# A DeltaNet block and a top-2 expert block on one core: a third of the expert slots at half width, routing and experts in one program block, inverse rows taken straight from their lanes

## The chip, the cores and the metric

The kernel runs on one core of one Trainium2 chip. The metric is the device time of one execution in microseconds; each figure is the median of several runs. TensorE (PE), VectorE (DVE), ScalarE (ACT), GpSimd (POOL) and SyncE (SP) each run an instruction stream of their own and meet by semaphores.

## The reference, cut to what matters

The input has 8 images of 192 channels and 16 x 16 places, so 2048 tokens. The first half is a chunked delta rule (12 heads of 16, chunks of 16 tokens); the second routes each token to 2 of 8 experts.

```python
def step(S, inp):                        # one chunk of 16 tokens, per image and head
    qi, ki, vi, bi = inp
    kk = einsum('bhid,bhjd->bhij', ki, ki)
    T = eye + where(strict, bi[..., :, None] * kk, 0.0)
    rhs = bi[..., None] * (vi - einsum('bhcd,bhde->bhce', ki, S))
    U = solve_triangular(T, rhs, lower=True)
    qk = einsum('bhid,bhjd->bhij', qi, ki)
    O = einsum('bhcd,bhde->bhce', qi, S) + einsum('bhij,bhje->bhie', where(incl, qk, 0.0), U)
    return S + einsum('bhcd,bhce->bhde', ki, U), O

x = x + conv(_ln_c(x))                   # conv: q, k, v, beta; the scan over 16 chunks; Wo; its own residual
t = tokens(x)
scores = _ln_t(t) @ gate_w.T + gate_b    # 8 experts, top 2, softmax over the two
for j in range(E):
    h = gelu(xf @ w_fc[j].T + b_fc[j])   # 192 -> 768
    out = out + comb[:, j:j + 1] * (h @ w_proj[j].T + b_proj[j])
t = t + xf + out                         # up to how the residuals are folded
```

## The kernel before, in words

The tokens stand in 16 tiles of 128 (8 chunks of 16 tokens each, one of each image). There are four stages, each a program block that all engines leave together.

**Mix** (eight batches of two tiles). It normalizes, projects to q, k, v and beta, and writes k, v, q, the masked q-k products (`d_pt`) and the masked k-k products (`d_n`) of every tile to DRAM. The triangular system of each chunk and head is inverted once. Its 16 x 16 products are laid out in lanes: one partition has one chunk of one image for 6 of the 12 heads (`load_lanes`), so that 128 partitions hold half of all chunks. GpSimd eliminates column by column (`eliminate`, lines 188 and 193, 15 pairs of operations of 90 to 384 elements a partition): for the first eight tiles during batches 4 to 7 of the mix (`lane_n`, `lane_m`; semaphore `s_inv`), for the last eight during the first five steps of the scan (`last_n`, `last_m`; `last_inv`).

The scan needs the inverse of a tile with its 128 tokens on the partitions, so the lanes change layout through DRAM: `store_lanes` (line 165) writes 64 lanes of 16 x 384 bytes per DMA to `d_mt`, and `load_inverse` (line 170) reads one tile of it, 128 x 768 bytes. The first half is stored by SP as the last thing of the mix; SP waits for it (`first_st`) as the first thing of the scan block and loads tiles 0 and 1. Behind them it loads the lanes of the second half, and then the tiles' data.

**Scan** (16 steps, one tile each). SP's queue is in order; in step `c` it loads k, v and q of tile `c+3` (when the buffers of two tiles before are free), the q-k products of `c+2` (after `o_done` of `c+1`) and the inverse of `c+4` into one of two `mtc` buffers (`inverse_in`, after `mb_done` of `c+2`). At `c` = 4 it waits for `last_inv` and stores the second half's lanes instead of a load; at `c` = 5 it waits for that store (`last_st`) and loads inverses 8 and 9. VectorE scales and spreads the inverse (`spread_m`, lines 856 and 862), TensorE multiplies it with k and v (line 1067), takes off the state's part (line 1097; the subtraction is line 908), updates the state (1107), forms the output (1121, 1128) and projects it (1149). Beside it the experts' weights come in, are scaled, and are split into a high and a low f16 part (`expert_in`, `expert_high`, `expert_low`), so that `w_up` has five pieces of an expert's first weight and its bias, and `pjh`, `pjl` the second weight.

**Routing.** Scores of all tokens (three f16 products), top 2 by VectorE, ranks of the tokens within each expert by TensorE. Each expert's tokens fill slots of 256 places; 16 slots' worth of tokens with up to 7 for rounding make 23 slots (`SL`) of two units (`ST` = 46). VectorE makes a place out of the rank (lines 1315 to 1332), one-hot rows of place and unit (`in_tile`, `of_tile`, lines 1338 to 1344), the owning expert of each slot (`past`, `owner`, lines 1347 to 1350, in one partition), and, from a product on TensorE (line 1433), the token of each place: `take` to read (line 1361) and `give` to write (line 1364). The normalized tokens go to DRAM as f16 pairs (`d_x`), and SP writes the residual to the output.

**Experts** (23 slots, unrolled, in a block of its own). Per slot, in the order of TensorE's queue: read the owner of the next slot (`value_load`, line 1504), `up` of the next slot (30 matmuls of 256 columns, line 1479; the weight's address comes from the owner's register), the transposes of the slot after it (six of 128 columns, line 1465), and `down` of this slot (a bias matmul, line 1490, and 36 matmuls of 192 columns, line 1498). ScalarE applies gelu (line 1542), VectorE splits it in a high and a low f16 half (1579, 1581), copies the transposed rows (1553) and scales the result by the gate (1590). GpSimd gathers the rows of a slot four slots ahead (line 1598, one indirect DMA of 128 rows for each unit) and adds the results to the output by an indirect DMA with accumulation (line 1615), each slot's after the one before has landed (`s_ysc`).

## Time and profile before

| | us |
|---|---|
| median of three runs | 496.57 (491.8 to 498.06) |
| the profiled execution | 499.79 |
| its span, first to last instruction | 498.0 |

Busy over the span: PE 378.2 us (76%), DVE 293.2 (59%), POOL 277.2 (56%), ACT 195.7 (39%). By stage: the mix to about 127 us, the scan to 271, the routing to 310, the experts to the end. The mean granted clock of TensorE is 0.806 of full speed; 1.00 stands for 2.4 GHz and 0.50 for 1.2 GHz.

In the rows below a line such as L1479 is a line of the kernel before. A timeline merges like instructions in order of time: start, time from the first start to the last end, engine, line, operation, output <- inputs, count, and in brackets how long the engine sat idle before it and what ended that. SPq and PEldq are sequencer instructions (DMA issues, register operations, loads of a register); they are not counted as busy time.

### The profile page before, as it was taken

Reading aid. Unit: us, or ns where it says so; the run is one execution under the profiler, and the core shown is the slowest. Engines: PE = TensorE matmul, PEld = TensorE weight load, DVE = VectorE, ACT = ScalarE, POOL = GpSimd, SP = SyncE. Lnnn points to the kernel's source line nnn. Section 1 sums busy time; section 2 is a strip of 40 time slices with the busy share of each in tenths; the row PEclk is TensorE's granted clock in tenths of the full one; section 3 lists DMA queues with packets and bytes.
Section 4 is the critical chain, followed back from the end, with each engine's and each line's share of the span. In section 5 each row is a group of like instructions: output and inputs, shape, how many; then the busy total and the mean of one; then the engine's idle time right before and its main releaser. Section 6 shows DMA issues by size and latency. Waiting matters only on the chain. (4 is left out here: it accounts for less than half of the span.)

```text
span 498.0 us, 20300 instructions
## 1 busy us (share of the span) xinstructions
PE 378.2 (76%) x8227; PEld 310.1 (62%) x8227; DVE 293.2 (59%) x617; ACT 195.7 (39%) x436; POOL 277.2 (56%) x323
## 2 busy tenths in 40 slices
PE   0568888674179798699982731699999999999980
PEld 0345665453158577587761621489988999899970
DVE  2645667587223475657776679356676666766550
ACT  3355655551123457277765520122212222122210
POOL 1342222996439996255551510717877777777562
PEclk9977878775555779689995555599999999999986
DMA  6012225253867239577750240204333333444322
GB/s 206 0 49 99 95 95 159 95 162 134 214 138 223 68 90 309 169 230 210 240 162 1 90 168 0 67 15 62 53 57 60 63 57 52 63 57 59 40 26 22
DMA packets 42385, 51.81 MB, mean 104 GB/s; under 512 B 13078, under 2 KB 38230, under 8 KB 42072
## 3 DMA queue, kind: packets, MB, share of 16 engines
q0 software_dynamic: 11632, 21.44, 21.2%
q1 hardware_dynamic: 30106, 27.83, 18.5%
q10 hardware_dynamic: 592, 1.77, 1.1%
q8 instruction: 39, 0.64, 0.5%
q14 instruction: 16, 0.13, 0.1%
HBM read 32.32 MB, written 18.71 MB: 102 GB/s over the span
## 5 line engine op out<-in xcount | busy, mean ns | idle before, releaser
L1615 POOL DMA_INDIRECT out<-yo,give x46 | 82.0, 1783 | 37.7 <-DVE yo L1590 27.9
L1479 PE MATMUL ps<-xs,w_up 128*128 128x256 f16 x552 | 79.4, 277 | 0.3 <-issue 0.3
L1598 POOL DMA_INDIRECT row<-d_x,take x46 | 46.6, 1012 | 35.9 <-SPq L1453 22.2
L1479 PEld LDWEIGHTS ps<-xs,w_up 128*128 x552 | 54.3, 99 | 8.2 <-issue 0.5
L1531 ACT ACTIVATE xb<-xs 64x256 f16<-64x256 f16 x23 | 9.6, 417 | 114.9 <-DVE xs L1553 114.9
L1581 DVE TENSOR_TENSOR hl<-hw,hh 128x512 f16<-128x512 f32 x69 | 48.4, 701 | 2.4
L1590 DVE TENSOR_SCALAR yo<-ps,slot_gate 128x192 f32<-128x192 f32 x46 | 17.1, 413 | 55.4 <-PE ps L1498 55.4
L1498 PE MATMUL ps<-pjh,hh 128*128 x276 | 46.3, 250 | 0.7 <-DVE hl L1581 0.7
L1498 PE MATMUL ps<-pjh,hl 128*128 x276 | 46.1, 249 | 0.0
L1498 PE MATMUL ps<-pjl,hh 128*128 x276 | 45.9, 249 | 0.0
L806 POOL TENSOR_SCALAR kx<-kvt,cst 128x192 f32<-128x192 f32 x32 | 30.2, 954 | 22.7 <-PE ps L1107 22.5
L1542 ACT ACTIVATE hw<-ps 128x512 f32<-128x512 f32 x69 | 35.8, 579 | 6.8 <-PE ps L1479 6.8
L1479 PE MATMUL ps<-xb,w_up 66*128 66x256 f16 x138 | 38.4, 278 | 0.0
L1579 DVE CAST hh<-hw 128x512 f16<-128x512 f32 x69 | 32.9, 476 | 3.9 <-ACT hw L1542 3.9
L626 PE MATMUL ps<-wqh,tTh 96*128 96x384 f16 (+1 forms) x64 | 25.7, 402 | 9.0 <-DVE tTl L528 7.0
L361 POOL TENSOR_TENSOR r_sb<-x_sb,tw 128x384 f32<-128x384 f32 (+1 forms) x8 | 8.0, 995 | 43.7 <-DVE tw L517 35.9
L666 PE MATMUL ps<-kqT 16*32 16x64 f32 x1536 | 21.2, 249 | 12.2 <-DVE gm L563 11.1
L666 PEld LDWEIGHTS ps<-kqT 16*32 16x32 f32 x1536 | 17.4, 112 | 16.3 <-issue 15.9
L534 DVE TENSOR_REDUCE ssw<-sqw 128x48 f32<-128x768 f32 x8 | 7.6, 953 | 32.8 <-POOL sqw L371 32.8
L1067 PE MATMUL ps<-kvt,mb 32*32 32x32 f32 x1536 | 20.4, 214 | 8.5 <-issue 8.5
L1498 PEld LDWEIGHTS ps<-pjh,hh 128*128 128x128 f16 x276 | 23.7, 99 | 5.0 <-issue 4.8
L626 PE MATMUL ps<-wqh,tTl 96*128 96x384 f16 (+1 forms) x64 | 25.7, 401 | 0.0
(222 smaller groups left out, 932.5 us busy)
## 6 DMA issues: line engine op xcount, KB each, us to landing
pjs<-wproj POOLq DMA_DIRECT2D x7, 576.0 KB, 7.6
d_kv<-kvw SPq DMA_DIRECT2D x8, 384.0 KB, 2.5
d_pt<-w_up SPq DMA_DIRECT2D x16, 192.0 KB, 2.3
kvt<-d_kv SPq DMA_DIRECT2D x16, 192.0 KB, 3.3
pt<-d_pt SPq DMA_DIRECT2D x16, 192.0 KB, 3.9
x_sb<-wfc POOLq DMA_DIRECT2D x8, 384.0 KB, 4.4
fcs<-wfc POOLq DMA_DIRECT2D x6, 384.0 KB, 4.9
d_q<-qw SPq DMA_DIRECT2D x8, 192.0 KB
```

Of the source, the lines that this page charges most:

```text
L626: last = nc.tensor.matmul(ps[:, bank, 0:width], ts[u][:, j, hf, :], ws[:, hf, first:first + width], start=(k == 0), stop=(k == 5))
L666: last = nc.tensor.matmul(ps[cols, 4 + q, 64 * a:64 * a + 64], kqT[j][rows, a, 0, cols], kqT[j][rows, a, :, cols], start=True, stop=True)
L806: last = nc.gpsimd.tensor_scalar(dst[:, :, a, :].rearrange("p g (h d) -> p g h d", d=D), src.rearrange("p (g h) d -> p g h d", g=HG), cst[ ...
L1067: last = nc.tensor.matmul(ps[rows, 4, 32 * h:32 * h + 32], mb[u][rows, h, :, :].rearrange("p c i -> p (c i)"), kvt[u][rows, h, :], start=T ...
L1479: last = nc.tensor.matmul(ps[:, NP * u + m // 2, (m % 2) * WIDE:(m % 2 + 1) * WIDE], w[k][:, m * 128:(m + 1) * 128], x, start=(k == 0), st ...
L1498: last = nc.tensor.matmul(y[half], hs[u][:, m // 2, at:at + TP], ws[:, m * C:(m + 1) * C], start=False, stop=(m == HB - 1 and k == 2), ski ...
L1542: nc.scalar.activation(hw[u][:, i, :], ps[:, NP * u + i, :], ACT.Gelu_apprx_tanh, scale=1.0 / WSCALE).then_inc(hw_done, 1)
L1579: nc.vector.tensor_copy(hh[u][:, i, :], hw[u][:, i, :]).then_inc(hh_done, 1)
L1581: nc.vector.tensor_tensor(hl[u][:, i, :], hw[u][:, i, :], hh[u][:, i, :], ALU.subtract)\
L1590: nc.vector.tensor_scalar(yo[s % YB][:, half, :], ps[:, 6, half * C:(half + 1) * C], slot_gate[:, at:at + 1], None, ALU.mult).then_inc(yo_ ...
L1598: nc.gpsimd.indirect_dma_start(row[s % RB][:, half, :], None, d_x.rearrange("p t c -> (p t) c"), bass.IndirectOffsetOnAxis(ap=take[:, at:a ...
L1615: nc.gpsimd.indirect_dma_start(out, bass.IndirectOffsetOnAxis(ap=give[:, at:at + 1], axis=0), yo[s % YB][:, half, :], None, compute_op=ALU ...
```

## The change

Three parts. First, a slot is either a pair of units (256 places, 16 slots) or a single unit (128 places, 7 slots, after the pairs); `ST` falls from 46 units to 39, and the routing works out pairs and single blocks per expert. Every loop over a slot's columns goes over `width(s)`. Second, the routing's code is put into functions that the experts' block calls first, so that the boundary between the two blocks goes, with finer semaphores (`take_in`, `give_in`, `owner_in`) in its place; the owner of a slot stands on the slot's own partition. Third, `d_mt`, `store_lanes` and their semaphores go: `load_inverse` copies a tile's inverse from the lanes to `mtc`, two DMAs of 8 partitions x 16 rows x 384 bytes; those of tiles 0 and 1 are issued in the mix, ahead of the last batch's stores. For that the lanes `lane_m` lie in the last three experts' part of `pjl`.

```diff
+PAIRS = 2 * NT * TP // WIDE
+SL = PAIRS + E - 1
+ST = 2 * PAIRS + E - 1
...
-        def store_lanes(eng, lanes, q, done):
...
-        def load_inverse(eng, c):
-            eng.dma_start(mtc[c % DEEP][:, :, :].rearrange("p h i -> p (h i)"), d_mt[c, :, :]).then_inc(ld_m[c % DEEP], 16)
+        inverses = [lanes_in[1], last_m]
+        def load_inverse(eng, c):
+            at = c % (NT // QT) * B
             for g in range(HS):
+                eng.dma_start(mtc[c % DEEP][:, g * LH:(g + 1) * LH, :].rearrange("p h j -> p (h j)"),
+                              inverses[c // (NT // QT)][LP * g + at:LP * g + at + B, :, :, :]
+                              .rearrange("p i h j -> p i (h j)")).then_inc(ld_m[c % DEEP], 16)
...
                     for b in range(B):
+                        if b + 1 == B:
+                            sp.wait_ge(s_inv, ONE + 2 * (CH - 1))
+                            for c in range(DEEP):
+                                load_inverse(sp, c)
                         step(b, b % 2, b // 2, 2 if b + 2 < B else 1 if b + 1 < B else 0)
...
-                    sp.wait_ge(s_inv, ONE + 2 * (CH - 1))
-                    store_lanes(sp, lane_m, 0, first_st)
...
-                    sp.wait_ge(first_st, 16 * HS)
-                    for c in range(DEEP):
-                        load_inverse(sp, c)
                     sp.wait_ge(end_n, 32)
                     load_lanes(sp, last_n, 1, last_ld)
...
-                        if c + 4 == NT // 2:
-                            sp.wait_ge(last_inv, 2 * (CH - 1))
-                            store_lanes(sp, last_m, QT - 1, last_st)
-                        elif c + 4 < NC:
-                            if c + 3 == NT // 2:
-                                sp.wait_ge(last_st, 16 * HS)
-                                inverse_in(NT // 2)
+                        if c + 4 < NC:
+                            if c + 4 == NT // 2:
+                                sp.wait_ge(last_inv, 2 * (CH - 1))
                             inverse_in(c + 4)
...
-            chain(nc.vector.tensor_reduce(tiles[:, :], more[:, :, :], AX.X, ALU.add))
+            nc.vector.tensor_reduce(items[:, 0, :], more[:, :, :].rearrange("p e (j s) -> p e j s", s=2)[:, :, :, 1],
+                                    AX.X, ALU.add)
+            chain(nc.vector.tensor_reduce(blocks[:, :], more[:, :, :], AX.X, ALU.add))
+            nc.vector.tensor_reduce(total[:, 0:1], items[:, 0, :], AX.X, ALU.add)
+            chain(nc.vector.scalar_tensor_tensor(items[:, 1, :], items[:, 0, :], -2.0, blocks[:, :], ALU.mult, ALU.add))
...
+            chain(nc.vector.tensor_tensor(beyond[:, :, :], ps[:, 4, 0:NT * E].rearrange("p (t e) -> p t e", e=E),
+                                          limit[:, :].unsqueeze(1).broadcast_to([128, NT, E]), ALU.is_ge))
...
+            chain(nc.vector.scalar_tensor_tensor(shift[:, :], lone[:, :], float(TP), ends[:, :], ALU.mult, ALU.subtract))
+            chain(nc.vector.tensor_tensor(beyond[:, :, :], beyond[:, :, :],
+                                          shift[:, :].unsqueeze(1).broadcast_to([128, NT, E]), ALU.mult))
+            chain(nc.vector.tensor_tensor(pos[:, :, :], pos[:, :, :], beyond[:, :, :], ALU.add))
...
-                    return pe.value_load(owner[0:1, s:s + 1], min_val=0, max_val=E - 1)
+                    return pe.value_load(owner[s:s + 1, 0:1], min_val=0, max_val=E - 1)
...
+        def units(s):
+            return (2 * s, 2 * s + 1) if s < PAIRS else (PAIRS + s,)
+        def width(s):
+            return TP * len(units(s))
...
                         for k in range(5):
-                            x = xb[u][:, :] if k == 4 else xs[u][:, (k % 3) * WIDE:(k % 3 + 1) * WIDE]
-                            last = nc.tensor.matmul(ps[:, NP * u + m // 2, (m % 2) * WIDE:(m % 2 + 1) * WIDE],
+                            n = width(s)
+                            x = xb[u][:, 0:n] if k == 4 else xs[u][:, (k % 3) * n:(k % 3 + 1) * n]
+                            last = nc.tensor.matmul(ps[:, NP * u + m // 2, (m % 2) * n:(m % 2 + 1) * n],
                                                     w[k][:, m * 128:(m + 1) * 128], x, start=(k == 0), stop=(k == 4))
...
                         for k, (hs, ws) in enumerate(((hh, ph), (hl, ph), (hh, pl))):
-                            for half in range(2):
+                            for half in range(halves):
...
+                route_gpsimd(pool)
+                for u in range(4):
+                    pool.wait_ge(st_x[u], ONE + 16 * (B // 2))
+                pool.wait_ge(take_in, ONE + 1)
                 for s in range(RB):
                     gather(s)
```

## Rows read from the trace of the kernel before

**Rows 1.** Busy by stretch: us; PE, PEld, DVE, ACT, POOL (count); clock, DMA share, GB/s.
```profile
120.60:134.70 14.10, 2.43 (x100) 1.83 (x101) 4.04 (x9) 1.62 (x4) 5.98 (x10) 0.50 0.63 172
...
187.20:220.60 33.40, 27.05 (x1114) 22.09 (x1104) 18.56 (x35) 18.15 (x45) 15.30 (x20) 0.80 0.83 246
220.60:257.40 36.80, 34.13 (x1676) 27.92 (x1668) 27.12 (x49) 27.45 (x67) 20.11 (x32) 1.00 0.68 199
...
430.66:486.20 55.54, 53.87 (x545) 48.02 (x542) 34.42 (x70) 13.02 (x28) 38.30 (x25) 0.97 0.40 48
```

**Rows 2.** Hand-over from mix to scan, GpSimd's last elimination and SyncE's queue: start, us, what.
```profile
120.21 0.42 POOL L193 TENSOR_TENSOR pjl<-pjl,prod 128x90 f32<-128x90 f32 x1
...
125.06 1.28 SPq L165 DMA_DIRECT2D d_mt<-pjl  x2
130.43 0.81 SPq L170 DMA_DIRECT2D mtc<-d_mt  x2
131.29 1.28 SPq L158 DMA_DIRECT2D last_n<-d_n  x2
```

**Rows 3.** VectorE and TensorE after a wait; in brackets idle before, and its releaser.
```profile
133.67 0.36 DVE L856 TENSOR_TENSOR mtc<-mtc,beta 128x192 f32<-128x192 f32 x1 [5.28 <-DMA mtc<-d_mt]
...
202.14 0.36 DVE L856 TENSOR_TENSOR mtc<-mtc,beta 128x192 f32<-128x192 f32 x1 [4.50 <-DMA mtc<-d_mt]
...
134.72 1.51 PE L1067 MATMUL ps<-kvt,mb 32*32 32x32 f32 x96 [5.87 <-issue]
```

**Rows 4.** DMA issues by line over the whole span: KB each, median us to landing.
```profile
mtc<-d_mt SPq DMA_DIRECT2D x16, 96.0 KB, 3.8
...
d_mt<-last_m SPq DMA_DIRECT2D x2, 384.0 KB, 9.8
```

**Rows 5.** TensorE in one pair slot, matmuls of one kind merged: start, us.
```profile
402.79 0.60 PE L1479 MATMUL ps<-xs,w_up 128*128 128x256 f16 x4
...
406.09 0.50 PE L1465 MATMUL ps<-ident,row 128*128 128x128 f16 x6
...
406.79 0.34 PE L1498 MATMUL ps<-pjh,hh 128*128 x2
...
409.77 0.60 PE L1479 MATMUL ps<-xs,w_up 128*128 128x256 f16 x4
```

**Rows 6.** Lines 1479, 1504: matmuls and PE's sequencer; ns min/median/max, first and last start.
```profile
L1479 PEldq ALU_OP  x24: 32/32/36, 320.3 to 323.8; - x24
...
L1479 PE MATMUL ps<-xs,w_up x14: 392/421/421, 320.3 to 323.7; 128*128 128x256 f16 x14
L1479 PEldq FUSED_REGOPS  x6: 46/46/52, 320.2 to 323.3; - x6
...
L1504 PEldq TENSOR_LOAD <-owner x1: 302/302/302, 408.3 to 408.3; - x1
...
L1479 PEldq FUSED_REGOPS  x1: 46/46/46, 409.1 to 409.1; - x1
```

**Rows 7.** VectorE in the routing, and GpSimd's first gather: start, us.
```profile
297.14 0.29 DVE L1326 TENSOR_TENSOR pos<-ps,base 128x128 f32<-128x128 f32 x1
297.47 0.42 DVE L1328 TENSOR_TENSOR keys<-sels,pos 128x256 f32<-128x256 f32 x1
...
305.41 0.92 DVE L1341 TENSOR_TENSOR of_tile<-count,highs 128x736 f16<-128x736 f16 x1
...
307.20 0.31 DVE L1347 TENSOR_TENSOR past<-cst,ends 1x161 f32<-1x161 f32 x1
...
309.03 0.19 DVE L1361 TENSOR_SCALAR take<-met 128x46 uint32<-128x46 f32 x1
...
310.85 1.56 POOL L1598 DMA_INDIRECT row<-d_x,take  x1 [22.19 <-SPq L1453]
```

**Rows 8.** The scatters: DMA issues by line (median us to landing), and the last one.
```profile
out<-yo,give POOLq DMA_INDIRECT x46, 3.7
...
489.26 1.56 POOL L1615 DMA_INDIRECT out<-yo,give  x1 [0.30 <-issue]
```

More of the change, by code:

```diff
@@ L1221, in program @@
         more = sbr("more", [128, E, NX])
-        tiles = sbr("tiles", [128, E])
-        before = sbr("before", [128, E, E])
+        blocks = sbr("blocks", [128, E])
+        items = sbr("items", [128, 2, E])
+        before = sbr("before", [128, 2, E, E])
+        ahead = sbr("ahead", [128, 2, E])
+        total = sbr("total", [128, 3])
+        lone = sbr("lone", [128, E])
+        limit = sbr("limit", [128, E])
         base = sbr("base", [128, E])
         ends = sbr("ends", [128, E])
-        past = sbr("past", [1, SL, E - 1])
@@ L1486, in down @@
                     ph, pl, bias = (t[:, ds(e, 1), :].rearrange("p e n -> p (e n)") for t in (pjh, pjl, bpw))
-                    y = [ps[:, 6, half * C:(half + 1) * C] for half in range(2)]
+                    halves = len(units(s))
+                    y = [ps[:, 6, half * C:(half + 1) * C] for half in range(halves)]
                     if s:
-                        pe.wait_ge(yo_done, ONE + 2 * s)
-                    nc.tensor.matmul(ps[:, 6, 0:2 * C], ones[0:2, :], bias.unsqueeze(1).broadcast_to([2, 2, C]),
+                        pe.wait_ge(yo_done, ONE + units(s - 1)[-1] + 1)
+                    nc.tensor.matmul(ps[:, 6, 0:halves * C], ones[0:2, :], bias.unsqueeze(1).broadcast_to([2, halves, C]),
                                      start=True, stop=False, skip_group_check=True)
@@ L1495, in down @@
                         for k, (hs, ws) in enumerate(((hh, ph), (hl, ph), (hh, pl))):
-                            for half in range(2):
-                                at = (m % 2) * WIDE + half * TP
+                            for half in range(halves):
+                                at = (m % 2) * width(s) + half * TP
                                 last = nc.tensor.matmul(y[half], hs[u][:, m // 2, at:at + TP],
@@ L1595, in gather @@
                 def gather(s):
-                    for half in range(2):
-                        at = 2 * s + half
+                    for half, at in enumerate(units(s)):
                         nc.gpsimd.indirect_dma_start(row[s % RB][:, half, :], None, d_x.rearrange("p t c -> (p t) c"),
```

434 lines of the change are left out of this document (223 added, 211 removed).

## The prediction

> **What bounds the kernel now.** I read the busy time by stretches first [rows 1]. It shows three stretches with room. From 120.6 to 134.7 us, between the first stage and the scan, TensorE works 2.4 of 14.1 us at a granted 0.50. From 187.2 to 220.6 four scan steps take 33.4 us (the `uo` subtraction, line 908, runs once a step), while the next six take 36.8, so 6.1 a step; the granted clock is 0.80 in the former and 1.00 in the latter. From 430.7 to 486.2 are the last eight expert slots: TensorE works 53.9 of 55.5 us, so there its own work is the bound.
>
> Next the timeline of SyncE's queue and of the waits at the two gaps [rows 2, 3]. At the first gap the queue stores the inverse rows to DRAM until 126.3, the block ends behind it, the loads go out at 130.43 only when that store has landed, and VectorE sits 5.28 us until they land; TensorE's first matmul of the scan is at 134.72. At the second, VectorE sits 4.50 us at 202.14 for the first inverse of the second half, which took the same way through DRAM.
>
> Last, TensorE within one pair slot [rows 5]. `up` starts at 402.79, the transposes at 406.09, `down` at 406.79, the next `up` at 409.77: 6.98 us a slot. 30 matmuls of 256 columns take 3.30 us (0.110 each), 36 of 192 take 2.98 (0.083 each). A matmul's time goes by its columns, so 128 would take 0.055; six transposes of 128 columns, 0.50 us from the first's start to the last's end, allow that. The second reading is of its sequencer [rows 6]: from 320.2 to 323.9, at half clock, 14 of the first `up`'s 24 matmuls over 128 rows ran (some 17 of all 30), but the sequencer went through all 30 register operations (24 and 6) that set their weight addresses, one every 0.12 us. So the sequencer runs ahead of the array, and its own pace is about 0.12 us for each register operation, whatever the matmul is.
>
> **The change part by part.** Times are against the profiled execution, 499.79 us (span 498.0); it lies 3.2 above the median of 496.57, so I take the sum off the median too.
>
> *Inverse rows, first half.* Removed: the store and both loads from DRAM at the hand-over. Added: SP waits, ahead of batch 7's stores, for the last elimination, then issues four loads. The last elimination ends at 120.6 and the queue stores the last tile just ahead of 125.06, so four issues of 0.4 us each, done by 122.3, delay at most the store of the tile before [rows 2]. The loads land some 3.8 us after issue, as the loads of the same tile do now [rows 4], by 126: before the block ends. The block ends 1.3 us earlier (the store's issue [rows 2]), and the wait of 5.28 us [rows 3] goes: 6.6 us. Late next is the load of the second half's lanes: issued at 131.29 now, it can go at 126.2, 5.1 earlier, and the next key and value loads queue behind it. Bounds 1.3 (if those queue up as before) and 6.6; I take **-6.0**.
>
> *Inverse rows, second half.* Removed: two stores of 384 KB that take 9.8 us to land [rows 4], the wait for them on SP, and behind it the loads of keys, values and queries. Each step's inverse is now two loads of half the width, read from eight lanes' partitions. The 4.50 us wait goes; with it should go the low clock after it. At the pace of the next six steps the four would take 24.5 of their 33.4 us. Bounds 4.5 and 8.9; I take **-8.0**, since the expert weights still load here.
>
> *Routing.* Chained VectorE operations of 128 elements stand 0.33 apart (297.14 to 297.47), small ones cost about 0.2 with their wait, unchained ones about 0.1 [rows 7]. Added ahead of `keys`: three of the first kind (1.0), one small (0.2), eight unchained (0.75), and four operations that double in length (0.3): +2.2. The owner of a slot: eight operations, half of them chained, for three (0.31 + 0.31 + 0.2): about 1.3 for 0.8, +0.5. Of the eight operations over `of_tile` (0.92 each) the four ahead of `take` shrink from 46 to 39 columns: -0.5. `take` ended at 309.22 and the first gather started at 310.85, behind the block boundary; now it waits for `take` alone. A start of 0.75 us stays (estimate): -0.9. Together **+1.3**, bounds +0.5 and +2.5. The other engines' work at the boundary (gelu table, gate products) was hidden behind the gathers and stays so.
>
> *Seven slots of 128 places.* Columns halve: for the array 30 x 0.055 + 3 x 0.055 + 0.25 + 18 x 0.083 = 3.6 us at full clock. At half clock those 17 matmuls of [rows 6] stand 0.2 apart, about twice 0.11, so the same slot needs 30 x 0.107 + 0.3 + 0.2 + 18 x 0.16 = 6.6 us. But no register operation goes: 30 x 0.12 for `up`, 12 x 0.12 for `down` (two weight slices in each of six blocks), 0.8 for reading the owner (408.3 to the next `up`'s first at 409.1), and 0.3 (estimate) of waits and the bias: 6.1 us for the sequencer [rows 6]. So a lone slot costs 6.1 us at full and 6.6 at half clock. I take 6.3: with 3.6 us of array work in 6.1 it may well be granted the low level at times. Counted from the start of the first lone `up` (430.7): one mixed slot of 6.5, six of 6.3, and a last `down` of 4.0 for 6.7 make 48.3 for 55.5, **-7.3**. At full clock throughout -10, at half -5. VectorE's work of a slot halves with the width, gathers and scatters go from two to one; none of them is late.
>
> The Trainium skill, "TensorE: Matmul & The Clock Gate", section "Wait — 56ns, not 53.3ns?", has matmuls of 128 columns follow each other every 55.6 ns at the full clock. By that rule alone a lone slot would be the 3.6 us of the array; the trace agrees with the figure (0.50 us for six transposes), but those set no register between them. The rows of the sequencer decide for 6.1; the other result is the first rival.
>
> *Tail.* The last slot has one scatter. The second now costs 0.30 + 1.56 = 1.86 us of issue [rows 8]; as a scatter begun by an idle queue may land later, I take **-1.5**, bounds -1 and -2.
>
> Sum: -6.0 - 8.0 + 1.3 - 7.3 - 1.5 = -21.5: 478.3 for the profiled execution, **475** for the median.
>
> **Rivals.**
> (a) The lone slots run at the array's rate. For it: six transposes in 0.50 us. Against it: the register operations. Then the scatters bound them, as each waits for the landing of the one before: 3.7 [rows 8] + 0.3 = 4.0 us a slot, seven of them 28 for 49, -21 in place of -7.3: 461.
> (b) The scan gives back only what was directly waited for, because the lane load, the key and value loads behind it, and the expert weights end last instead: -1.3 and -4.5 in place of -14. For it: those loads share the DMA engines (busy 0.63 and 0.83 in these stretches [rows 1]). Against it: 0.77 MB of small pieces leaves each stretch. -13.3: 483.
> (c) Slower: the new loads land late. Each reads 48 KB from eight partitions only, and one is needed in every step. A load is issued about one step (6 us) before its use, so it decides from a landing of about 7 us on (21.5 us of gain over 12 steps is 1.8 a step). At the 9.8 us of the stores with pieces of the same 384 bytes, 4 us a step over 12 steps would cost 48 and the second-half gain: 496.6 + 48 - 13.5 = 531. Against it: those 9.8 us were for 1024 pieces beside expert weights; here it is 128.
> The Trainium skill, "DMA: Bandwidth & Descriptors", section "Why a DMA increments its semaphore by 16 and not by 1", spreads a transfer over as many DMA engines, at most 16, as divide the outermost size of both sides; here that would be 8. No run so far shows such a load; by it (c) is a little likelier.
> (d) It doesn't do what it says: the scan only moves its wait to the next load, and the lone slots drop to half clock with new stalls: within 2%.
>
> **How the numbers follow.** Forecast 0.60 (its own range 468 to 482), (a) 0.12, (b) 0.22, (c) 0.03, (d) 0.03. 2% of the median, about what a measurement of this kernel can tell from no change, is 9.9 us: faster means below 486.6. Forecast, (a) and most of (b), with its bounds up to 488, lie there: 0.90; same 0.07; slower 0.03. The range takes in half of (a) and nearly all of (b): 463 to 486.
>
> **What would show it.** Right: TensorE's first scan matmul near 128; no wait of VectorE for `mtc` over 1 us; steps 5 to 9 at 6 to 7 us each; the first `up` about 1.3 us later than the shifted scan would give; lone slots 6 to 6.6 us apart with the register operations 0.12 apart. Wrong: lone slots near 4 us (the sequencer's pace isn't a floor), `mtc` landings above 6 us, or a scan that starts early but has the same steps.

## The result, and the profile after

| | us |
|---|---|
| kernel before, median of 4 runs (one more than ahead of the prediction) | 496.06 (491.8 to 498.06) |
| changed kernel, median of 4 runs | 477.6 (472.84 to 480.16) |
| ratio, 95% interval | 0.9607 (0.9501 to 0.9713) |
| profiled execution of the changed kernel (its span) | 480.16 (478.4) |

The change made the kernel faster by 18.5 us on the medians and by 19.6 on the two profiled executions; 21.5 was forecast. The sum is nearly right, but its terms are not: one is off by 4.4 us in the profiled executions, and one has nearly the right size for a wrong reason. Here and below a ratio is taken over fast runs alone (those within about 1.5% of the kernel's fastest), so it need not be the quotient of the medians, and the profiled execution of the changed kernel is a slow one.

Busy time by stretch in the changed kernel (columns as in [rows 1]): steps 0 and 1 of the scan, steps 5 to 9, steps 9 to 15, and the lone slots.

```profile
129.60:147.00 17.40, 10.33 (x376) 8.11 (x376) 3.82 (x6) 4.28 (x12) 15.94 (x21) 0.60 0.86 205
...
185.59:210.00 24.41, 22.70 (x1138) 18.57 (x1130) 18.56 (x34) 18.19 (x45) 13.09 (x18) 1.00 0.75 209
210.00:246.76 36.76, 34.05 (x1676) 27.86 (x1664) 27.15 (x50) 27.33 (x67) 20.21 (x32) 1.00 0.76 230
420.30:466.20 45.90, 43.00 (x401) 34.30 (x398) 22.48 (x64) 7.81 (x27) 20.82 (x15) 0.96 0.26 33
```

The stretch from step 5 to step 9 fell from 33.40 to 24.41 us, the granted clock in it rose from 0.80 to 1.00, and it now runs at the pace of the steps behind it (36.76 for six, as before). From the first lone `up` to TensorE's end it is 45.9 us for the 55.5 of [rows 1]. TensorE is still busy there for 43.0 us at a granted 0.96, so its busy time didn't halve with the columns.

The hand-over in the changed kernel, timeline of SyncE's queue:

```profile
121.29 2.77 SPq L172 DMA_DIRECT2D mtc<-pjl  x4
...
127.72 1.29 SPq L159 DMA_DIRECT2D last_n<-d_n  x2
...
132.06 3.39 SPq L172 DMA_DIRECT2D mtc<-pjl  x4
```

TensorE in the first step of the scan, same kernel and view:

```profile
129.64 1.51 PE L1065 MATMUL ps<-kvt,mb 32*32 32x32 f32 x96 [0.54 <-issue]
...
143.41 1.26 PE L1126 MATMUL ps<-uo,pt 32*32 32x16 f32 x80 [4.83 <-issue]
```

TensorE's first scan matmul moved from 134.72 to 129.64. But the four loads took 2.77 us to issue and not 1.6, and the block did not end earlier (`last_n` is issued 3.6 us sooner, at 127.72, because nothing is waited for in front of it). In the first step there are two gaps: TensorE stops for 4.83 us in the middle of the output matmuls of step 0, and VectorE waits 7.77 us for the inverse rows of step 2, as its timeline shows:

```profile
143.50 0.44 DVE L854 TENSOR_TENSOR mtc<-mtc,beta 128x192 f32<-128x192 f32 x1 [7.77 <-DMA mtc<-pjl]
...
147.99 0.35 DVE L906 TENSOR_TENSOR uo<-ub,ps 128x192 f32<-128x192 f32 x1 [1.84 <-PE ps L1095]
...
185.59 0.36 DVE L906 TENSOR_TENSOR uo<-ub,ps 128x192 f32<-128x192 f32 x1 [0.29 <-PE ps L1095]
...
194.08 0.34 DVE L854 TENSOR_TENSOR mtc<-mtc,beta 128x192 f32<-128x192 f32 x1
...
210.00 0.35 DVE L906 TENSOR_TENSOR uo<-ub,ps 128x192 f32<-128x192 f32 x1 [0.29 <-PE ps L1095]
```

The second of these gaps is not new. The kernel before had it too, as SyncE's queue and VectorE's timeline in it show:

```profile
137.16 2.69 SPq L170 DMA_DIRECT2D mtc<-d_mt  x2
...
145.49 0.36 DVE L856 TENSOR_TENSOR mtc<-mtc,beta 128x192 f32<-128x192 f32 x1 [4.67 <-DMA mtc<-d_mt]
```

The loads for steps 2 and 3 go out from 137.16 on, and VectorE waits 4.67 us for the rows of step 2, until 145.49, some 8 us behind their issue.

The `uo` subtraction (now line 906) marks the steps. Step 1 is at 147.99 (151.16 before, so 3.2 earlier), step 5 at 185.59 (187.24 before, 1.65 earlier), step 9 at 210.00. At 194.08 stands what was the 4.50 us wait at 202.14 [rows 3]: the first inverse of the second half, and no wait.

GpSimd works off the second half's elimination between the steps; behind that, in the same queue, it issues the third expert's weights. Its timeline shows the first and the last instruction of the elimination and the first of the five loads:

```profile
134.98 0.48 POOL L192 TENSOR_TENSOR prod<-last_n,last_m 128x90 f32<-128x90 f32 x1 [0.67 <-DMA last_n<-d_n]
...
170.39 0.43 POOL L197 TENSOR_TENSOR last_m<-last_m,prod 128x90 f32<-128x90 f32 x1
...
177.36 0.58 POOL L757 DMA_DIRECT2D x_sb<-wfc  x1 [2.30 <-DVE pjl L879]
```

The same three in the kernel before, from the second profile of it that was taken for this study (`before_again` below):

```profile
143.95 0.50 POOL L188 TENSOR_TENSOR prod<-last_n,last_m 128x90 f32<-128x90 f32 x1 [11.29 <-DMA last_n<-d_n]
...
181.28 0.43 POOL L193 TENSOR_TENSOR last_m<-last_m,prod 128x90 f32<-128x90 f32 x1
...
183.12 0.59 POOL L752 DMA_DIRECT2D x_sb<-wfc  x1
```

So the elimination is through 11 us sooner, and the weights are issued 6 us sooner.

Where the 19.6 us of the profiled executions went, from row to row (the last scan result is the last addition of `y`; the ends of the lone slots are those of the windows):

| | before | after | change |
|---|---|---|---|
| step 5 of the scan starts at | 187.24 | 185.59 | -1.65 |
| steps 5 to 15 | 70.17 | 61.17 | -9.00 |
| step 15 to the last scan result | 11.03 | 11.68 | +0.65 |
| last scan result to the first `up` | 51.88 | 52.34 | +0.46 |
| first `up` to the first lone `up` | 110.37 | 109.53 | -0.84 |
| first lone `up` to TensorE's end | 55.5 | 45.9 | -9.6 |
| TensorE's end to the start of the last scatter | 3.06 | 1.79 | -1.27 |
| last scatter to the end of the span | 8.74 | 10.41 | +1.67 |

### The profile page after: what moved, and what is told of

It reads as the page before. It is cut to its first block and busy times, and to the rows that moved or that the text cites. A ratio compares the mean times of both kernels' runs of the same rounds, so it can differ in the third digit from the quotient of the medians.

```text
span 478.4 us, 20005 instructions
## 1 busy us (share of the span) xinstructions
PE 362.8 (76%) x8080; PEld 292.1 (61%) x8080; DVE 280.6 (59%) x627; ACT 190.1 (40%) x436; POOL 254.2 (53%) x309
## 3 DMA queue, kind: packets, MB, share of 16 engines
q10 hardware_dynamic: 592, 1.77, 1.3%
## 5 line engine op out<-in xcount | busy, mean ns | idle before, releaser
L1653 POOL DMA_INDIRECT out<-yo,give x39 | 68.4, 1755 | 48.0 <-DVE yo L1625 37.5
L1508 PE MATMUL ps<-xs,w_up 128*128 128x256 f16 (+1 forms) x552 | 77.8, 260 | 2.3 <-issue 2.1
L1565 ACT ACTIVATE xb<-xs 64x256 f16<-64x256 f16 (+1 forms) x23 | 8.8, 384 | 130.8 <-DVE xs L1588 130.8
L1632 POOL DMA_INDIRECT row<-d_x,take x39 | 39.4, 1009 | 35.2 <-DVE take L1379 23.6
L1617 DVE TENSOR_TENSOR hl<-hw,hh 128x512 f16<-128x512 f32 (+1 forms) x69 | 42.5, 616 | 2.4
L1528 PE MATMUL ps<-pjh,hl 128*128 x234 | 42.5, 249 | 0.0
L1508 PE MATMUL ps<-xb,w_up 66*128 66x256 f16 (+1 forms) x138 | 36.0, 261 | 0.0
L1577 ACT ACTIVATE hw<-ps 128x512 f32<-128x512 f32 (+1 forms) x69 | 31.3, 513 | 6.9 <-PE ps L1508 6.9
L1615 DVE CAST hh<-hw 128x512 f16<-128x512 f32 (+1 forms) x69 | 28.6, 415 | 3.4 <-ACT hw L1577 3.4
L631 PE MATMUL ps<-wql,tTh 96*128 96x384 f16 (+1 forms) x64 | 25.8, 403 | 0.0
```

Of the source, the lines that this page charges most:

```text
L631: last = nc.tensor.matmul(ps[:, bank, 0:width], ts[u][:, j, hf, :], ws[:, hf, first:first + width], start=(k == 0), stop=(k == 5))
L1508: last = nc.tensor.matmul(ps[:, NP * u + m // 2, (m % 2) * n:(m % 2 + 1) * n], w[k][:, m * 128:(m + 1) * 128], x, start=(k == 0), stop=(k ...
L1528: last = nc.tensor.matmul(y[half], hs[u][:, m // 2, at:at + TP], ws[:, m * C:(m + 1) * C], start=False, stop=(m == HB - 1 and k == 2), ski ...
L1577: nc.scalar.activation(hw[u][:, i, 0:2 * width(s)], ps[:, NP * u + i, 0:2 * width(s)], ACT.Gelu_apprx_tanh, scale=1.0 / WSCALE).then_inc(h ...
L1615: nc.vector.tensor_copy(hh[u][:, i, 0:n], hw[u][:, i, 0:n]).then_inc(hh_done, 1)
L1617: nc.vector.tensor_tensor(hl[u][:, i, 0:n], hw[u][:, i, 0:n], hh[u][:, i, 0:n], ALU.subtract)\
```

## The experiments

The kernel before came out between 485.19 and 502.4 us beside these (medians 494.86 to 498.63), so differences of some 3 us between kernels of different groups of runs are not settled; the readings rest on rows. The table at the end of this section has every ratio.

**Do the parts add up?** `scan_only` is the kernel before with the inverse rows' part of the diff and nothing else:

```diff
+            for c in range(DEEP):
+                load_inverse(sp, c)
...
-        store_lanes(sp, lane_m, 0, first_st)
...
-            store_lanes(sp, last_m, QT - 1, last_st)
```

> The kernel before with the change of the inverse rows alone (old slots, old routing in its own block). If the parts add up as the two traces say, the scan's last result comes 10.0 us earlier (268.4 to 258.4) and nothing else moves: about 486 against 496. If the scan's gain rests on the new slots or is given back later (gathers, clock), it is 490 or more. If the slots and the routing gave less than the traces say, it is 481 or less.

486.17 (481.92 to 488.74), and the steps 5 to 9 take 24.4 us there as well. The scan's last result comes at 255.87 in this execution, 12.6 us earlier than before and not 10.0: step 5 starts at 183.28, 2.3 us ahead of the changed kernel's, with the same scan. So the scan's part and the rest add up to within some 3 us; the ratio alone (0.9641 to 1.0066) doesn't tell this kernel from the one before.

**What sets the pace of a lone slot?** TensorE's line of `up` (1508) in one lone slot of the changed kernel, in the form of [rows 6]:

```profile
L1508 PE MATMUL ps<-xs,w_up x24: 215/217/228, 438.7 to 442.2; 128*128 128x128 f16 x24
L1508 PEldq ALU_OP  x24: 32/32/32, 438.8 to 442.2; - x24
L1508 PEldq FUSED_REGOPS  x6: 46/46/46, 438.6 to 441.8; - x6
```

The start of this slot and of the next in TensorE's timeline:

```profile
438.74 0.58 PE L1508 MATMUL ps<-xs,w_up 128*128 128x128 f16 x4 [0.39 <-issue]
...
444.99 0.23 PE L1508 MATMUL ps<-xs,w_up 128*128 128x128 f16 x1 [0.42 <-issue]
```

The 24 and 6 register operations take from 438.6 to 442.2, as in [rows 6], though the 30 matmuls have half the columns now; the slot takes 6.25 us. `slots_static` takes these operations away from the lone slots, and with them the owner that the routing found, so it leaves out which expert these slots belong to:

```diff
 def expert(s):
+    if s >= PAIRS:
+        return s - PAIRS
     return pe.value_load(owner[s:s + 1, 0:1], min_val=0, max_val=E - 1)
```

> The changed kernel, but its seven lone slots use experts 0 to 6, fixed when the program is built, in place of the owners found by the routing: their matmuls need no register operation and no owner is read for them. Sequencer theory: a lone slot falls from 6.2 us to the 4.0 to 4.4 that the array (3.6) and the scatters (3.7 to landing and 0.3 to the next) allow, the whole by 10 to 13 us to about 465. Rival (the chain through ScalarE, VectorE and the transposes, or the granted clock, sets the 6.2): the slot stays at 5.8 to 6.2 and the whole within 2 us of the changed kernel.

TensorE's timeline in `slots_static`: a lone slot's first matmuls, its transposes behind the 30 of `up`, and the next slot's first:

```profile
421.40 0.39 PE L1508 MATMUL ps<-xs,w_up 128*128 128x128 f16 x4
...
423.11 0.33 PE L1493 MATMUL ps<-ident,row 128*128 128x128 f16 x3
...
425.05 0.39 PE L1508 MATMUL ps<-xs,w_up 128*128 128x128 f16 x4
```

465.33 (462.9 to 469.81). The 30 matmuls now stand 57 ns apart (421.40 to 423.11) and the slot takes 3.65 us. Four of the six periods are 3.6 to 3.9; of the others one still holds a pair's `down` (5.3) and one a wait of 1.2 for gathered rows (5.0). So the sequencer's work (the register operations and the read of the owner) was the floor, and without it the array sets the pace.

The Trainium skill, "TensorE: Matmul & The Clock Gate", section "Wait — 56ns, not 53.3ns?", gives 55.6 ns from one matmul of 128 columns to the next at the full clock; this run agrees with 57.

Of the sequencer's time 0.8 us a slot was put down to the read of the owner. `owners_early` does the seven reads during pair slots 8 to 14, `owners_at_start` ahead of the first slot:

```diff
 # owners_early
-after = expert(s + 1)
+after = lone.pop(s + 1) if s + 1 >= PAIRS else expert(s + 1)
+if 0 <= s - PAIRS + E < E - 1:
+    lone[s + E] = expert(s + E)
 # owners_at_start
+pe.wait_ge(owner_in, ONE + 1)
+lone = {s: expert(s) for s in range(PAIRS, PAIRS + 4)}
 pe.wait_ge(take_in, ONE + 1)
...
+lone[PAIRS + 4] = expert(PAIRS + 4)
 transposes(0)
+lone[PAIRS + 5], lone[PAIRS + 6] = expert(PAIRS + 5), expert(PAIRS + 6)
 transposes(1)
...
-after = expert(s + 1)
+after = lone[s + 1] if s + 1 >= PAIRS else expert(s + 1)
```

> The changed kernel, but TensorE's sequencer reads the seven lone slots' owners during pair slots 8 to 14, where the array is the bound and it has some 0.9 us to spare, and not between lone slots. Sequencer theory: the 0.8 us of the read leave each lone slot, 6.2 to about 5.4, the pair slots stay at 6.98; the whole -4 to -6. Rival (the read lies beside the wait for VectorE or the array): lone slots stay within 0.2 us, the whole within 1 us.

Busy time by stretch in `owners_early`: seven pair slots that each read a second owner, and the lone slots.

```profile
369.53:421.40 51.87, 51.73 (x509) 43.24 (x509) 30.58 (x63) 12.90 (x28) 38.85 (x26) 1.00 0.35 51
421.40:462.78 41.38, 40.32 (x401) 32.84 (x398) 22.36 (x64) 7.82 (x27) 20.58 (x14) 1.00 0.28 35
```

The lone slots fell to 41.4 us (45.9 in the changed kernel), but the seven pair slots rose from 48.8 (seven times 6.98) to 51.9: the 0.9 us to spare that I had put down for them were not there. 474.43 (471.66 to 476.73).

> The changed kernel, but the seven lone owners are read ahead of the first expert slot, where TensorE waits for VectorE's gate columns and for the gathered rows (four before the gate matmuls, one behind them, two between the first two transposes), and not in pair slots. The read in pair slots cost these 0.3 to 0.6 us each and so gave back most of the 4.5 that the lone slots gained. Sequencer theory: lone slots at 5.4 to 5.6, pair slots back at 6.98, the first expert slot not later: the whole -4 to -5, about 473. Rival (the lone slots' gain was the reads' clock or spacing, or the reads delay the first slot): -2 or less.

The lone slots in `owners_at_start`:

```profile
417.53:458.87 41.34, 40.27 (x401) 32.87 (x398) 22.33 (x64) 7.83 (x27) 20.67 (x15) 1.00 0.29 36
```

41.3 us, 5.5 a slot, with pair slots at 6.98; the first `up` starts 9.3 us behind `take` (9.7 in the changed kernel). 471.65 (468.44 to 472.86), ratio to the kernel before 0.9471 (0.9372 to 0.957). The rows show it ahead of the changed kernel by 4.6 us in the lone slots, which is 0.65 a read; the two ratios' intervals still overlap.

**What gave the second half its 9 us?** The prediction says the removed copy. The first kernel to disagree was meant for something else: `lanes_late` issues the load of the second half's lanes behind the first loads of the scan.

```diff
-sp.wait_ge(end_n, 32)
-load_lanes(sp, last_n, 1, last_ld)
 kv_q_in(2)
 inverse_in(2)
 inverse_in(3)
+sp.wait_ge(end_n, 32)
+load_lanes(sp, last_n, 1, last_ld)
```

> The changed kernel, but the load of the second half's lanes (last_n, 2048 pieces) is issued behind the keys, values, queries of step 2 and the inverse rows of steps 2 and 3. Backlog theory (the inverse rows of step 2 land at 143.4 because they stand in the DMA queue behind the lanes and beside the first expert's weights): VectorE's 7.8 us wait for them falls below 4, uo of step 1 (147.99) comes 1 to 4 earlier, GpSimd's elimination ends about 10 later (181) but still before SyncE asks for it at 183.7; the whole 0 to -3. Rival (a load from eight partitions is slow by itself, some 8 to 10 us from issue to landing): the wait stays within 2 us of what it is and the whole is the same.

VectorE's timeline in `lanes_late`, the `uo` of steps 5 and 9:

```profile
185.96 0.34 DVE L905 TENSOR_TENSOR uo<-ub,ps 128x192 f32<-128x192 f32 x1
...
219.31 0.34 DVE L905 TENSOR_TENSOR uo<-ub,ps 128x192 f32<-128x192 f32 x1
```

GpSimd's timeline, the last instruction of the elimination and the first load behind it:

```profile
183.30 0.63 POOL L197 TENSOR_TENSOR last_m<-last_m,prod 128x90 f32<-128x90 f32 x1
...
185.96 0.58 POOL L757 DMA_DIRECT2D x_sb<-wfc  x1
```

The waits in this stretch (engine and line waiting, what for: us in total, times, longest):

```profile
ACT w_up L1007 <- DMA pjs<-wproj: 5.8, 1, 5.8
```

485.03 (482.11 to 488.42), 7 us worse than the changed kernel on the medians. VectorE's wait in step 1 hardly changed (7.3 us), so the lanes are not what the inverse rows of step 2 wait for. What changed is the second half: steps 5 to 9 take 33.35 us again, as in the kernel before, though there is no copy in this kernel. GpSimd ends its elimination at 183.9, issues the third expert's weights at 186.0, and ScalarE waits 5.8 us for them. Two kernels test this from both ends. `lanes_late_weights_early` lets GpSimd issue those weights at step 4, ahead of the rest of the elimination:

```diff
-elif c % 2 == 1 and c >= 5:
+elif c == 4:
+    expert_in(pool, 2)
+elif c % 2 == 1 and c >= 7:
     expert_in(pool, (c - 1) // 2)
```

> The kernel with the late lanes, but GpSimd issues the third expert's weights one step sooner, ahead of the last three rounds of its elimination (at about 179.7 in place of 186.0, after the elimination it was 177.4 in the changed kernel). If the late weights make the second half's stall (ScalarE waited 5.8 us for them there), steps 6 to 9 fall from 36.2 us together by 4 or more, though the elimination then ends some 2.8 later still; the whole 479 to 483 for 485. If the end of the elimination itself, by the inverse rows of step 8, makes it, the steps stay or grow; the whole 485 to 488.

VectorE's timeline, `uo` of steps 5 and 9:

```profile
187.86 0.34 DVE L907 TENSOR_TENSOR uo<-ub,ps 128x192 f32<-128x192 f32 x1
...
214.10 0.36 DVE L907 TENSOR_TENSOR uo<-ub,ps 128x192 f32<-128x192 f32 x1 [0.26 <-PE ps L1096]
```

Steps 5 to 9 fall by 7 us, to 26.2, though the elimination ends at 188.8, later than in any other kernel; the weights are issued from 181.1. (The expectation's 36.2 for the stretch in `lanes_late` is no row; it is 33.35.) The whole went to 482.63 (481.7 to 483.94) only; the step from `uo` of step 1 to that of step 2 took 16.9 us in the profiled execution. `before_lanes_first` keeps the DRAM copy and everything else of the kernel before, and turns one order round:

```diff
+sp.wait_ge(end_n, 32)
+load_lanes(sp, last_n, 1, last_ld)
 sp.wait_ge(first_st, 16 * HS)
 for c in range(DEEP):
     load_inverse(sp, c)
-sp.wait_ge(end_n, 32)
-load_lanes(sp, last_n, 1, last_ld)
```

> The kernel before, DRAM copy and all, with one thing turned round at the hand-over: SyncE issues the load of the second half's lanes ahead of its wait for the stored inverse rows, not behind the loads of them. Theory from the run with the late lanes (the second half's 9 us come from GpSimd being through with its elimination earlier, and so issuing the third expert's weights earlier, not from the copy that is gone): the elimination starts at about 135 to 137 and ends at 171 to 174 (182.6 before), the third expert's weights are issued at about 178 (184 before), steps 6 to 9 fall to some 6.5 each, the whole to 486 to 491. Rival (the removed stores and the wait behind them made the gain, as the prediction has it): the four steps stay at 8 or more, the whole at 494 to 498.

VectorE's timeline: `uo` of step 5, the second half's first inverse, `uo` of step 9:

```profile
189.88 0.35 DVE L908 TENSOR_TENSOR uo<-ub,ps 128x192 f32<-128x192 f32 x1
...
198.50 0.34 DVE L856 TENSOR_TENSOR mtc<-mtc,beta 128x192 f32<-128x192 f32 x1
...
214.23 0.35 DVE L908 TENSOR_TENSOR uo<-ub,ps 128x192 f32<-128x192 f32 x1 [0.32 <-PE ps L1097]
```

GpSimd's timeline, the end of the elimination and the first load of the third expert's weights:

```profile
172.53 0.43 POOL L193 TENSOR_TENSOR last_m<-last_m,prod 128x90 f32<-128x90 f32 x1
...
181.86 0.59 POOL L752 DMA_DIRECT2D x_sb<-wfc  x1 [2.30 <-DVE pjl L881]
```

The DMA issues of the same kernel (KB each, median us to landing):

```profile
d_mt<-last_m SPq DMA_DIRECT2D x2, 384.0 KB, 5.6
```

Steps 5 to 9 take 24.35 us with the copy in place, and the second half's first inverse is not waited for: its stores landed in 5.6 us, not in the 9.8 of [rows 4]. They were issued at 188.03, 4 us behind the last load of the third expert's weights (184.07) and 9 ahead of the fourth's (197.07); in the kernel before they went out at 185.44, between the third expert's loads (183.99 to 186.19). The price is at the front, where TensorE's first scan matmul came at 140.79. On the whole this version gained nothing that the timing shows (493.91, 489.2 to 496.35, against 494.86; by its ratio it is 0.8% slower). Its profiled execution of 492.58 is 5 us under that of the kernel before below, but the two are from groups of runs in which the kernel before itself differs by 3.8 (494.86 and 498.63). The forecast of 486 to 491 for the whole was wrong, and why the shorter stretch doesn't reach the whole stays open.

> The kernel before, unchanged, for a second profile. If its second-half stall is part of the kernel and not of one execution: VectorE waits 2 us or more for the first inverse rows of the second half, the third expert's weights are issued behind the elimination at about 184, and the four steps 5 to 9 take 30 us or more together. If that was one execution: 27 or less.

VectorE's timeline, the same three instructions:

```profile
187.64 0.35 DVE L908 TENSOR_TENSOR uo<-ub,ps 128x192 f32<-128x192 f32 x1 [0.18 <-PE ps L1097]
...
201.86 0.36 DVE L856 TENSOR_TENSOR mtc<-mtc,beta 128x192 f32<-128x192 f32 x1 [4.86 <-DMA mtc<-d_mt]
...
219.80 0.33 DVE L908 TENSOR_TENSOR uo<-ub,ps 128x192 f32<-128x192 f32 x1
```

The unchanged kernel, profiled once more (497.64), shows the same stall: 4.86 us of wait, and 32.2 us for steps 5 to 9. It belongs to the kernel.

**What took back the first half's gain?** `weights_late` moves all of the first expert's weights one step later, `half_weights` the output matrix alone (the same edit for the last of the five loads):

```diff
+if c == 1:
+    expert_in(pool, 0)
 if c == 0:
-    expert_in(pool, 0)
     pool.wait_ge(wo_h, 1)
```

> The changed kernel, but GpSimd issues the first expert's weights (1.7 MB) one step later, about 140.7 in place of 130.4. Backlog theory: with the weights gone from the DMA engines between 131 and 142, both the 7.8 us wait of VectorE for the inverse rows of step 2 and the 4.8 us stall of TensorE inside the output of step 0 shrink to under 2 us, uo of step 1 comes 4 to 5 us earlier; the weights now meet those of expert 1, so ScalarE's first conversion (154.6) may wait: the whole -1 to -4. Rival (slow by itself): the wait and the whole stay.

VectorE's timeline in `weights_late`: the inverse rows of step 2, `uo` of steps 1 and 2:

```profile
135.37 0.36 DVE L855 TENSOR_TENSOR mtc<-mtc,beta 128x192 f32<-128x192 f32 x1 [1.73 <-DMA mtc<-pjl]
...
142.61 0.35 DVE L907 TENSOR_TENSOR uo<-ub,ps 128x192 f32<-128x192 f32 x1 [4.66 <-PE ps L1096]
...
157.63 0.35 DVE L907 TENSOR_TENSOR uo<-ub,ps 128x192 f32<-128x192 f32 x1 [1.21 <-PE ps L1096]
```

TensorE's timeline, within step 1:

```profile
152.00 0.43 PE L1120 MATMUL ps<-s_sb,qT 128*32 128x64 f32 x4 [5.95 <-issue]
```

The wait for the inverse rows of step 2 falls from 7.77 to 1.73 us, TensorE's stall in step 0 is gone, and step 1 comes at 142.61, 15.1 behind the first scan matmul (18.4 in the changed kernel). The rows are there 5.4 us behind their issue (129.96), for 11.4 in the changed kernel, so the eight-partition loads are not that slow by themselves. But TensorE then stalls for 5.95 us in step 1, while the weights pass, and step 2 is late: 479.47 (478.18 to 480.79).

> The changed kernel, but of the first expert's weights the output half (0.58 of 1.7 MB) is issued one step later, at about 140.7. Backlog theory: VectorE's wait for the inverse rows of step 2 falls from 7.8 to 3 to 5 us and TensorE's stall in step 0 with it, uo of step 1 comes 2 to 4 us earlier, and ScalarE's first conversion at 154.6 finds its weights (so that step 2 isn't late, as it was with all weights late); the whole -1 to -4. Rival: what is gained in step 1 is lost in step 2 or 3 again (loads of the second expert, half clock), the whole within 1 us.

VectorE still waits 7.1 us there for the inverse rows of step 2, TensorE's stall is down to two of 1.2 and 1.3; 476.35 (474.62 to 480.51), no different from the changed kernel. `all_together` takes both away at once, on top of `owners_at_start`:

```diff
+# end of ScalarE's part of the mix; four mtc buffers for two
+act.wait_ge(s_inv, ONE + 2 * (CH - 1))
+for c in range(AHEAD):
+    load_inverse(act, c)
...
+if c == 1:
+    expert_in(pool, 0, (1,))
 if c == 0:
-    expert_in(pool, 0)
+    expert_in(pool, 0, (0,))
```

> The kernel with the owners read at the start, and three edits at the hand-over on top: the inverse rows of steps 0 to 3 are all loaded from ScalarE's queue at the end of the mix (four buffers for two), none from SyncE's in the mix, and half of the first expert's weights one step later. Theory (two things hold step 1 back in the changed kernel, VectorE's 7.8 us wait for the inverse rows of step 2 and TensorE's 4.8 us stall within its output matmuls; either alone is enough, so one edit alone gains little): SyncE leaves the mix 1 to 3 us earlier, VectorE's wait is gone, TensorE's stall under 3 us, uo of step 1 lies 12 to 15 us behind TensorE's first scan matmul (18.4 in the changed kernel), the whole 2 to 5 below the owners at the start: 467 to 470. Rival (steps 1 to 4 are held by TensorE's own work at half clock and by the weights, whenever they come): uo of step 5 within 1 us of what it was against the first matmul, the whole 470 to 473.

ScalarE's queue in `all_together`:

```profile
120.06 6.57 ACTq L173 DMA_DIRECT2D mtc<-pjl  x8
```

TensorE's timeline in the first step:

```profile
129.75 1.50 PE L1067 MATMUL ps<-kvt,mb 32*32 32x32 f32 x96 [0.55 <-issue]
...
141.11 1.26 PE L1128 MATMUL ps<-uo,pt 32*32 32x16 f32 x80 [0.65 <-issue]
```

VectorE's wait is gone, TensorE's stall is 0.65, and step 5 lies 50.6 us behind the first scan matmul (55.95 in the changed kernel, 53.7 in `owners_at_start`). But ScalarE needs 6.57 us to issue eight loads, so it is now the last to leave the mix, and the scan starts no sooner. 471.75 (470.3 to 473.45): no better than `owners_at_start` as far as these runs can tell.

**What is the merged block worth?** `two_blocks` puts the routing back in a block of its own:

```diff
                 route_sync(sp)
 
+            @block.vector
+            def _(dve):
+                route_vector(dve)
...
+            @block.tensor
+            def _(pe):
+                route_tensor(pe)
+
+        with nc.Block() as block:
+
...
-                route_tensor(pe)
...
-                route_gpsimd(pool)
```

> The changed kernel with the routing in a block of its own again and nothing else undone. By the prediction's term for the boundary (-0.9) the first gather comes 0.7 to 1.5 us later behind the take (0.93 now, 1.63 before), the whole +0.7 to +2. GpSimd's last drain took 4.7 us before and 6.4 in every kernel with the new slots: if the merged block makes it longer, it is 4.7 here; if the seven slots with one scatter do, it stays 6.4.

From VectorE's `take` to GpSimd's first gather it is 1.77 us (298.19 to 299.96), for 1.11 in the changed kernel (301.10 to 302.21): 0.7 for the 0.9 of the prediction. It doesn't reach the end: the first `up` starts 9.9 behind `take` for 9.7, and the time is 477.16 (474.73 to 477.99). The last stretch from scatter to end stays 10.4, so the merged block is not its cause.

| kernel | median us | ratio to before (95%) |
|---|---|---|
| scan_only | 486.17 | 0.9853 (0.9641 to 1.0066) |
| slots_static | 465.33 | 0.946 (0.9247 to 0.9673) |
| owners_early | 474.43 | 0.9684 (0.9544 to 0.9823) |
| owners_at_start | 471.65 | 0.9471 (0.9372 to 0.957) |
| lanes_late | 485.03 | 0.9826 (0.9656 to 0.9996) |
| lanes_late_weights_early | 482.63 | 0.9707 (0.9613 to 0.9802) |
| before_lanes_first | 493.91 | 1.0081 (1.001 to 1.0151) |
| weights_late | 479.47 | 0.9742 (0.9603 to 0.9881) |
| half_weights | 476.35 | 0.9729 (0.9609 to 0.9848) |
| all_together | 471.75 | 0.9567 (0.9514 to 0.9621) |
| two_blocks | 477.16 | 0.9745 (0.9624 to 0.9865) |

## Why the prediction was right or wrong

**Inverse rows, first half: -6.0 forecast, -1.65 found in the profiled execution, -3.0 to -4.7 in others.** The step that failed is "late next is the load of the second half's lanes". That load did go 3.6 us sooner, but it was not what was late: behind it, beside the first expert's weights, the inverse rows of step 2 landed 11 us after their issue, and TensorE stalled at the same time in step 0. The trace ahead of the prediction already showed it: the inverse rows of step 2 landed some 8 us behind their issue there, and VectorE waited 4.67 us, while the prediction named no wait at that step and went by the 3.8 us of [rows 4], a median over the whole scan. Two of its own signs against this half did show: a wait for `mtc` over 1 us (7.77) and a landing above 6 (11). The first matmul came at 129.64 for "near 128", because an issue of these loads takes 0.69 us and not the 0.4 of the old ones, and because the elimination ended 0.6 us later in this execution. The direct gain is there (5.1 us at the first matmul), and part of it is lost to the queue, as rival (b) has it. `weights_late` shows the weights to be what the rows wait for. So 3.2 us were left at step 1. That 1.65 were left at step 5 is one execution's: between the two `uo` the changed kernel took 37.60 us at a granted 0.65, the kernel before 36.08 at 0.67, and `owners_at_start`, which has the same scan, 35.24 at 0.72. In the five other kernels with this scan (`scan_only`, `slots_static`, `owners_early`, `owners_at_start`, `two_blocks`) step 5 starts at 182.97 to 184.23, which is 3.0 to 4.7 ahead of the two profiles of the kernel before (187.24 and 187.64). So the half is worth 3 to 5 us, between the forecast and rival (b)'s 1.3.

The Trainium skill, "DMA: Bandwidth & Descriptors", section "Queues, rings and completion order", has each DMA engine take turns between the queues it has work for, a packet at a time. The wait that goes from 7.77 to 1.73 with the weights moved would fit small pieces that take turns with large ones; no run here separates that from a plain lack of bandwidth.

**Inverse rows, second half: -8.0 forecast, -9.0 found, by another mechanism.** The step "removed: two stores that take 9.8 us to land, the wait for them on SP" put the gain down to the copy. The copy is harmless when it comes at a quiet time (`before_lanes_first`: 24.35 us with it), and without it the stall is there in full when the elimination is late (`lanes_late`: 33.35). What counts is the order in GpSimd's queue: an early load of the lanes ends the elimination early, and the third expert's weights behind it then land before ScalarE needs them, and pass before the second half's inverse rows, keys and values are needed. Counted against `uo` of step 5, these weights are issued 0.0 us ahead of it in `lanes_late` and 3.3 and 4.5 in the two profiles of the kernel before (33.35, 33.40 and 32.16 us for steps 5 to 9); 6.7 in `lanes_late_weights_early`, 8.0 in `before_lanes_first` and 8.2 in the changed kernel (26.24, 24.35 and 24.41). The change got this because SyncE no longer waits for a store before it loads the lanes: they now go out ahead of the first expert's weights (127.72 and 130.37) and no longer behind them (131.29 and 129.55), and their median landing, by the DMA view over the whole span, falls from 11.9 to 5.6 us.

**Routing: +1.3 forecast, +0.46 found.** `keys` came 4.0 us behind the copy of `load` (289.50 against 285.49) for 1.84, so 2.2 as worked out; the owner and the narrower `of_tile` cancelled, as forecast, and the boundary gave 0.7 at the gather. The start of 0.75 us that the sum kept there was an estimate that no row shows; from the end of `take` to the gather it is 0.93. The difference is behind `take`, where the first `up` came 1.6 sooner, only 0.2 of it by the merged block; where the other 1.4 come from was not tried.

**Lone slots: -7.3 forecast (its terms give -7.2), -9.6 found, and -0.84 in the pair slots ahead.** The mechanism is right: the register operations, not the columns, set the slot. The six periods have a mean of 6.30 us, which is the 6.3 I took. Mis-sized is the end: the last slot's `up` to TensorE's end took 8.1 us for 6.3 + 4.0. The pair slots ahead were not counted at all. Of their 0.84 us 0.17 lie in the last one, which has only three transposes of the first lone slot, and 0.70 in the stretch of the first two `up` (12.02 for 12.72), which takes 11.7 to 12.8 in the other kernels too and so shows no gain. The low clock that I allowed for hardly came (0.96 over all). Rival (a), the array's rate, is what `slots_static` has once the register operations are gone, and only then.

**Tail: -1.5 forecast; -1.27 found, and +1.67 behind it** that no term has: from the last scatter to the end of the span. Every kernel with the seven lone slots has 10.4 us there and every one with the old slots 8.7, whether the routing has a block of its own or not. GpSimd shows no work in it behind that scatter, and the DMA view shows no traffic in the last 7 us or so of the span, for 5 before. What it is stays open. The gain itself is less than the scatter's 1.86 us, because the last scatter now waits for the one before it to land (467.99, 1.3 us behind its scaled result).

Rival (c) is out: the loads from eight partitions are late once, for the queue beside them, and 194.08 and its successors show no wait in the second half. On how many engines such a load is spread no view here shows. Rival (d) is out with the result. The total was close because misses cancel, which is luck: in the profiled executions 4.4 us in the first half, 0.65 in the scan's last step, 0.2 in the tail and 1.67 behind it were mostly made up by 3.1 more in the slots, 1.0 in the second half and 0.8 in the routing.

## What to carry to other kernels

Before a gain is put down to a copy that goes, look at what else moves with it: here a load that had stood behind the copy's wait moved ahead, and turning round that order alone, with the copy kept, removed the same stall (though not time from the whole). When a tile is halved, compare the array's time per tile with the sequencer's (register operations for computed addresses, reads of a register): below some width the second is the floor, and reads belong where the engine waits anyway. A load issued sooner didn't help here while something larger was passing, and of two waits that ended together, taking away one gained nothing. A median over a whole stage hides the few loads that are late: look at the wait of each step.

## What the runs showed that I had not expected

TensorE's sequencer has no 0.9 us to spare in a pair slot. A second read of an owner made seven pair slots 51.9 us for 48.8, 0.4 each, though the array had looked like the only bound there.

TensorE stops in the middle of matmuls that wait for no semaphore, in the first steps of the scan, while weights pass through the DMA engines: 4.83 us at 143.41 in the changed kernel and 2.3 to 3.7 in the five others with its scan; 5.95 us at 152.00 when the weights go one step later; 0.65 when half of them do and the queue is shorter. In the stretch of that stall the DMA view shows a transfer of instructions beside the weights (here of the changed kernel from 138 to 144 us: queue and kind, packets, MB, share of the 16 engines):

```profile
q0 software_dynamic: 211, 0.87, 44.0%
...
q8 instruction: 1, 0.02, 1.1%
```

That the engine waits for its own code there is argued from this, not shown; `all_together` has a transfer of instructions at that place too (134 to 142 us), beside a stall of 0.65.
